# A selective-scan layer on one core: the order of the stage ahead of the scan, and who makes the scan's drive

## The chip, the cores and the metric

The kernel runs on one core of one Trainium2 chip. The metric is the device time of one execution in microseconds (us), lower is better; where several runs of a kernel were made, their median is given.

## The reference

The program is two transformer-like layers: cross attention, self attention and a mixture of experts, then cross attention, a Mamba block with a quantized feed-forward part, and a second mixture of experts, on 64 sequences of 32 tokens with 128 channels (T = 2048 tokens). The change touches the Mamba block alone, with 256 inner channels and 16 states:

```python
def mamba_block(x, in_proj_w, conv_w, conv_b, x_proj_w, dt_proj_w, dt_proj_b, A_log, D, out_proj_w):
    u, res = jnp.split(x @ in_proj_w.T, 2, axis=-1)
    u_c = ...                       # causal convolution over time, 4 taps, per channel, plus conv_b
    u = jax.nn.silu(jnp.transpose(u_c, (0, 2, 1)))
    x_dbl = u @ x_proj_w.T
    dt, Bm, Cm = jnp.split(x_dbl, [DT_RANK, DT_RANK + D_STATE], axis=-1)
    delta = jax.nn.softplus(dt @ dt_proj_w.T + dt_proj_b)
    A = -jnp.exp(A_log)
    deltaA = jnp.exp(delta[..., None] * A)
    deltaBu = delta[..., None] * Bm[:, :, None, :] * u[..., None]
    def step(h, inp):
        dA, dBu, Ct = inp
        h = dA * h + dBu
        return (h, jnp.einsum('bdn,bn->bd', h, Ct))
    ...
    y = jnp.transpose(ys, (1, 0, 2)) + u * D
    y = y * jax.nn.silu(res)
    return y @ out_proj_w.T
```

## The kernel before

Stages follow each other, each a block in which every engine has its own list of instructions, written out by hand; the order within a list is the order of the code, between lists only semaphores count. At the end of a block all engines meet. Two of these stages change.

**The input stage** (`ssm_in_stage`) holds channels in the partitions and tokens in the free dimension, in two halves of 128 channels (`h`) and four quarters of 512 tokens (`q`). TensorE projects (`project`), and for quarter 0 also does the convolution (`conv`, with taps folded into the weights); VectorE convolves the other quarters (its own `conv`), ScalarE applies Silu. Then `x_dbl` makes the rows dt, B and C of a quarter (TensorE), ScalarE copies them out (`x_rows`), VectorE makes the low part of the B and C rows (`rows_lo`), and TensorE makes the step sizes (`step_sizes`). The softplus of a step size z is max(z, 0) + log(1 + exp(-|z|)): ScalarE makes |z| and max(z, 0) (`z_parts`), the exponential (`exp`) and the logarithm (`log`). For small e = exp(-|z|) the logarithm is replaced by a polynomial: ScalarE makes a square (`square`) into `tiny`, VectorE two multiplications and a mask (`series`), and in `softplus` it picks the one or the other under the mask and adds max(z, 0). Last, `du` is the product of step size and u: GpSimd makes it for quarters 0 to 2, VectorE for quarter 3 (L1743). Silu of the second half of the projection gives `gate`: eight matmuls and eight ScalarE instructions at the end of both lists. `tiny` and `mask` have two buffers, so `square(q)` waits for `softplus(q-2)`. In between, VectorE quantizes the feed-forward weights (`wq`). Silu, Exp and Ln have tables of their own, and ScalarE loads one wherever its list changes from one to another.

**The scan stage** (`ssm_scan_stage`) goes through 64 steps i: four blocks k of 512 tokens (SBLK) by 16 states n; both channel halves go together, 1024 columns in an instruction. In a step TensorE spreads the rows B and C of the state over all partitions (`spread_b` into the PSUM bank `ss_b_ps`, `spread_c` into `ss_c_ps`, one bank each), ScalarE makes the decay exp(delta x a) (two instructions, L1829) and copies the C rows out of PSUM (`ss_c_rows`, L1836), VectorE makes the drive, du x B (L1849), and runs the scan (L1856), GpSimd multiplies the states with C (`ss_states_c`, L1888), and TensorE adds this up over the states in PSUM (`add_up`, L1806, two matmuls that the trace shows as four). `ss_decay`, `ss_drive`, `ss_states`, `ss_c_rows` and `ss_states_c` have two buffers each. TensorE's list in step i is `spread_c(i+1)`, `spread_b(i+2)`, `add_up(i-1)`; VectorE's is `drive(i+1)`, `scan(i)`. `spread_b` waits until the drive that read its bank is done, `spread_c` until the C rows are copied. After step n = 1 of a block VectorE finishes the block before (`finish`, L1863), for which `add_up` of the new block waits, and after n = 2 GpSimd multiplies it with the gate (L1882).

## Time and profile before

| | us |
|---|---|
| median of 3 runs | 1676.88 |
| these runs | 1670.65 to 1684.37 |
| the profiled execution | 1671.8 |
| its span, first to last instruction | 1670.0 |
| input stage, about | 1080.4 to 1150.0 |
| scan stage, about | 1150.0 to 1394 |

Busy over the whole span: TensorE (PE) 81%, VectorE (DVE) 66%, ScalarE (ACT) 52%, GpSimd (POOL) 51%. These are means over some fifteen stages that follow each other, so they say little of the two in question; the stage is read by its own window. The time outside the span is 1.8 us.

### The profile page before, as it was taken

The page shows a single profiled execution, that of the slowest core. Times are in us where ns is not written, and L with a number is a line of the kernel's source. Part 1 is how long each engine was busy: PE and PEld are TensorE (multiplying, and loading weights), DVE is VectorE, ACT ScalarE, POOL GpSimd, SP SyncE. Part 2 cuts the span into 40 slices and gives each one's busy share as a digit, 9 for nine tenths or more (in the row PEclk, how much of TensorE's full clock was granted, in tenths as well). Part 3 has the DMA queues.
Part 4 walks back from the last instruction along what each step waited for, and adds up shares of the span by engine and source line. Part 5 has one row for each costly group of instructions (what it writes and reads, how often), then busy time and mean ns, then how long its engine had stood idle before and what let it go on. Part 6 is the DMA issues. An engine that isn't in the chain of part 4 may idle for free. (4 is left out here: it accounts for less than half of the span.)

```text
span 1670.0 us, 28425 instructions
## 1 busy us (share of the span) xinstructions
PE 1347.4 (81%) x8143; PEld 1040.3 (62%) x8146; DVE 1109.9 (66%) x2438; ACT 868.8 (52%) x2065; POOL 852.8 (51%) x974
## 2 busy tenths in 40 slices
PE   5999999574883699999999999775887784637994
PEld 4888988463662599999999999521222233224663
DVE  5777775645336467677676676669999995864444
ACT  4777776441231366666666666565545554721221
POOL 4555554323764366566566566414666663024552
PEclk9999999586996699999999999876989998557998
DMA  3222221421112100000000000100000002020113
GB/s 81 66 67 63 66 66 42 82 78 42 45 43 64 48 22 23 19 18 21 18 18 21 18 21 5 47 0 1 0 1 0 0 0 101 1 76 24 38 38 91
DMA packets 91846, 61.60 MB, mean 37 GB/s; under 512 B 13299, under 2 KB 85881, under 8 KB 91762
## 3 DMA queue, kind: packets, MB, share of 16 engines
q1 hardware_dynamic: 86194, 51.12, 11.2%
q0 software_dynamic: 4992, 9.32, 2.1%
q8 instruction: 41, 0.67, 0.2%
q14 instruction: 43, 0.35, 0.1%
q10 hardware_dynamic: 576, 0.13, 0.0%
HBM read 43.71 MB, written 17.73 MB: 37 GB/s over the span
## 5 line engine op out<-in xcount | busy, mean ns | idle before, releaser
L633 POOL TENSOR_TENSOR x_probs<-x_probs,x_recip_den 128x578 f32<-128x578 f32 (+1 forms) x192 | 213.7, 1113 | 228.1 <-DVE x_recip_den L541 228.1
L1888 POOL TENSOR_TENSOR ss_states_c<-ss_states,ss_c_rows 128x1024 f32<-128x1024 f32 x64 | 151.3, 2365 | 85.8 <-DVE ss_states L1856 76.5
L1806 PE MATMUL ss_y_ps<-ss_states_c,all_ident 128*128 128x512 f32 x256 | 135.2, 653 | 44.8 <-POOL ss_states_c L1888 35.8
L310 PE MATMUL x_probs_T_ps<-all_ident,x_probs 128*96 128x128 f32 (+2 forms) x1152 | 159.1, 274 | 11.0 <-DVE x_probs_T_lo L560 4.2
L424 ACT ACTIVATE x_probs_T_hi<-x_probs_T_ps 97x768 fp32r<-97x768 f32 x128 | 103.9, 811 | 102.6 <-PE x_probs_T_ps L310 102.6
L560 DVE TENSOR_TENSOR x_probs_T_lo<-x_probs_T_ps,x_probs_T_hi 97x768 fp32r<-97x768 f32 x128 | 122.5, 957 | 49.8 <-ACT x_probs_T_hi L424 47.2
L310 PEld LDWEIGHTS x_probs_T_ps<-all_ident,x_probs 128*96 128x96 f32 (+2 forms) x1152 | 134.0, 136 | 26.3 <-issue 11.8
L1856 DVE TENSOR_TENSOR_SCAN ss_states<-ss_decay,ss_drive 128x1024 f32<-128x1024 f32 x64 | 146.0, 2282 | 0.0
L415 ACT ACTIVATE x_probs<-x_scores,x_neg_max 128x289 f32<-128x289 f32 x256 | 125.8, 500 | 4.5 <-DVE x_neg_max L534 3.0
L323 PE MATMUL x_values_ps<-x_probs_T_hi,x_ctx_rows_hi 96*128 96x256 f32 (+1 forms) x384 | 119.1, 310 | 1.2 <-DVE x_probs_T_lo L560 0.8
L275 PE MATMUL x_keys_T_ps<-all_QT,all_M 128*128 (+1 forms) x768 | 109.4, 288 | 13.0 <-PEq L735 6.6
L275 PEld LDWEIGHTS x_keys_T_ps<-all_QT,all_M 128*128 128x128 f32 x768 | 100.0, 201 | 16.1 <-issue 7.4
L1806 PEld LDWEIGHTS ss_y_ps<-ss_states_c,all_ident 128*128 128x128 f32 x256 | 45.8, 199 | 100.7 <-POOL ss_states_c L1888 54.0
L323 PE MATMUL x_values_ps<-x_probs_T_lo,x_ctx_rows_hi 96*128 96x256 f32 (+1 forms) x384 | 108.4, 282 | 0.0
L323 PE MATMUL x_values_ps<-x_probs_T_hi,x_ctx_rows_lo 96*128 96x256 f32 (+1 forms) x384 | 108.0, 281 | 0.0
L429 ACT ACTIVATE x_values_T<-x_values_ps 128x256 f32<-128x256 f32 x192 | 74.3, 387 | 58.0 <-PE x_values_ps L323 58.0
L323 PE MATMUL x_values_ps<-x_probs_T,x_ctx_rows 96*128 96x256 f32 (+1 forms) x384 | 97.3, 389 | 2.0 <-ACT all_O L434 1.4
L534 DVE TENSOR_REDUCE x_neg_max<-x_scores 128x2 f32<-128x578 f32 x128 | 94.5, 738 | 0.8 <-PE x_scores L292 0.8
L1829 ACT ACTIVATE ss_decay<-ssmi_delta,ssmw_a 128x496 f32<-128x496 f32 x128 | 81.6, 669 | 22.8 <-DVE ss_states L1856 22.8
L1849 DVE TENSOR_TENSOR ss_drive<-ssm_du,ss_b_ps 128x1024 f32<-128x1024 f32 x64 | 78.1, 1221 | 12.8 <-PE ss_b_ps L1789 6.3
L1836 ACT ACTIVATE ss_c_rows<-ss_c_ps 128x512 f32<-128x512 f32 x64 | 38.2, 596 | 90.1 <-POOL ss_states_c L1888 70.2
L292 PE MATMUL x_scores<-x_keys_T_hi,x_folded_q_hi 128*128 128x290 f32 x256 | 82.3, 322 | 0.5 <-ACT x_probs L415 0.5
(434 smaller groups left out, 3600.2 us busy)
## 6 DMA issues: line engine op xcount, KB each, us to landing
x_ctx_rows<-in_ctx SPq DMA_DIRECT2D x64, 96.0 KB
kv_a<-x_normed_rows SPq DMA_DIRECT2D x64, 96.0 KB
x_ctx_rows<-kv_a SPq DMA_DIRECT2D x64, 96.0 KB
moe1w_w_in_T<-in_moe_w_in_T SPq DMA_DIRECT2D x8, 512.0 KB, 6.9
x_ctx_rows<-in_ctx SPq DMA_DIRECT2D x64, 32.5 KB
kv_b<-x_normed_rows SPq DMA_DIRECT2D x64, 32.5 KB
x_ctx_rows<-kv_b SPq DMA_DIRECT2D x64, 32.5 KB
moe0w_w_in_T<-in_moe_w_in_T SPq DMA_DIRECT2D x8, 256.0 KB, 4.1
```

The lines of the kernel that those rows point to most:

```text
L275: last = pe.matmul(Hp[:, h * P:(h + 1) * P], w["M"][:, 4 * n + h, :], rhs, start=True, stop=True)
L292: last = pe.matmul(S[par(j)][:, r, 0:KW], lhsT, KT[b][:, i % 2, :], start=(n == 0), stop=(n == len(PAIRS) - 1))
L310: last = pe.transpose(Tp[0:rows[c], o // 512, o % 512:o % 512 + P], Pr[:, par(j), r, cols[c]:cols[c] + rows[c]], w["ident"][:])
L323: last = pe.matmul(Zp[:, 0:256], CV[a][0:rows[c], i % (NB if first else 4), c, :], PT[b][0:rows[c], par(j), c, :], start=(c == 0 and n == ...
L415: last = act.activation(Pr[:, par(j), r, :], src[:, r, 0:KEYS], ACT.Exp, bias=NM[:, par(j), r:r + 1], accum_out=DEN[:, par(j), r:r + 1])
L424: act.activation(PT[0][:, par(j)], src, ACT.Copy).then_inc(s_pt if first else s_phi, 1)
L534: dve.tensor_reduce(NM[:, par(j), :], src[:, :, 0:KEYS], AX.X, ALU.max, negate=True).then_inc(s_max, 1)
L560: dve.tensor_tensor(PT[1][:, par(j)], src, PT[0][:, par(j)], ALU.subtract).then_inc(s_pt, 1)
L633: pool.tensor_tensor(Pr[:, par(j)], Pr[:, par(j)], RD[:, par(j), :].rearrange("p (r o) -> p r o", o=1).to_broadcast([P, 2, KEYS]), ALU.mul ...
L1806: last = pe.matmul(Yp[:, h, :], w["ident"][:], HC[:, i % 2, h, :], start=(n == 0), stop=(n == NS - 1))
L1856: dve.tensor_tensor_scan(flat(H[:, i % 2]), flat(dA[:, i % 2]), flat(dB[:, i % 2]), 0.0, ALU.mult, ALU.add).then_inc(s_h, 1)
L1888: pool.tensor_tensor(HC[:, i % 2], H[:, i % 2], both(cs[:, i % 2, :]), ALU.mult).then_inc(s_hc, 1)
```

## The change

In the input stage: `gate(0)` to `gate(4)` of TensorE's list move up between projections and step sizes, and `gate(0)` to `gate(2)` of ScalarE's list move up in front of the first exponential; all squares come ahead of the logarithms, since `tiny` and `mask` now have a buffer for each quarter; the four logarithms, then five gates, and then a two-element exponential end ScalarE's list. VectorE makes all four `series`, then all four `softplus`, and makes `du` of every quarter itself; GpSimd's three products go. The matmul that sums the weights moves from the bank of the step sizes to a bank of the projection and behind `x_dbl(2)`, and the quantization waits for it there.

In the scan stage: the last quarter of each half's block, columns 384 to 511 (from DCOL on), goes to GpSimd. As GpSimd takes the B rows from SBUF, ScalarE copies these 128 columns out of the bank (`b_rows`, new, `ss_b_rows` with two buffers), two steps ahead; VectorE's drive waits for this copy in place of the matmul, and the scan waits for both parts of the drive.

```diff
-        tiny = sb("tiny", [P, 2, 2, NQ])
-        mask = sb("mask", [P, 2, 2, NQ], mybir.dt.uint8)
+        tiny = sb("tiny", [P, Q, 2, NQ])
+        mask = sb("mask", [P, Q, 2, NQ], mybir.dt.uint8)
...
                 def gate(n):
 
-                    if n == 0:
-                        pe.wait_ge(s_si, 8)
-                    wait(pe, s_g, n - 1)
+                    if n < 2:
+                        pe.wait_ge(s_si, 4)
+                    elif n in (4, 5):
+                        pe.wait_ge(s_dc, n + 1)
+                    else:
+                        pe.wait_ge(s_g, n - 1 if n < 4 else n - 3)
+                    if n == 5:
+                        pe.wait_ge(s_wr, 1)
                     m = 2 + n // Q
-                    pe.matmul(ub[:, 1 + n % 2, :], W[:, m * P:(m + 1) * P], w["QT"][:, quarter(n % Q)], start=True,
+                    pe.matmul(ub[:, GATE[n], :], W[:, m * P:(m + 1) * P], w["QT"][:, quarter(n % Q)], start=True,
                               stop=True).then_inc(s_gm, 1)
...
-                for q in range(Q - 1):
-                    pool.wait_ge(s_sp, q + 1)
-                    pool.tensor_tensor(v["du"][:, :, quarter(q)], v["delta"][:, :, quarter(q)],
-                                       v["u"][:, :, quarter(q)], ALU.mult)
                 clear(pool, old)
...
                     dve.tensor_tensor(delta, delta, v["du"][:, :, quarter(q)], ALU.add).then_inc(s_sp, 1)
+                    dve.wait_ge(s_sp, q + 1)
+                    dve.tensor_tensor(v["du"][:, :, quarter(q)], delta, v["u"][:, :, quarter(q)], ALU.mult)
...
+    DCOL = 3 * SBLK // 4
...
+        bs = sb("b_rows", [P, 2, SBLK - DCOL])
...
             @blk.scalar
             def _(act):
+                def b_rows(i):
+
+                    act.wait_ge(s_bm, i + 1)
+                    wait(act, s_dp, i - 1)
+                    act.activation(bs[:, i % 2, :], Bp[:, DCOL:], ACT.Copy).then_inc(s_b, 1)
+
+                b_rows(0)
+                b_rows(1)
                 act.wait_ge(s_z, 1)
...
                     act.activation(cs[:, i % 2, :], Cp[:], ACT.Copy).then_inc(s_c, 1)
+                    if i + 2 < NSTEP:
+                        b_rows(i + 2)
...
-                    dve.wait_ge(s_bm, i + 1)
+                    dve.wait_ge(s_b, i + 1)
                     wait(dve, s_h, i - 1)
-                    dve.tensor_tensor(dB[:, i % 2], v["du"][:, :, block(k)], both(Bp[:]), ALU.mult).then_inc(s_db, 1)
+                    dve.tensor_tensor(dB[:, i % 2, :, 0:DCOL], v["du"][:, :, k * SBLK:k * SBLK + DCOL],
+                                      both(Bp[:, 0:DCOL]), ALU.mult).then_inc(s_db, 1)
...
                     dve.wait_ge(s_db, i + 1)
+                    dve.wait_ge(s_dp, i + 1)
...
+                def drive(i):
+
+                    k, n = steps[i]
+                    pool.wait_ge(s_b, i + 1)
+                    wait(pool, s_h, i - 1)
+                    pool.tensor_tensor(dB[:, i % 2, :, DCOL:], v["du"][:, :, k * SBLK + DCOL:(k + 1) * SBLK],
+                                       both(bs[:, i % 2, :]), ALU.mult).then_inc(s_dp, 1)
+
+                drive(0)
                 for i, (k, n) in enumerate(steps):
+                    if i + 1 < NSTEP:
+                        drive(i + 1)
                     pool.wait_ge(s_c, i + 1)
                     pool.wait_ge(s_h, i + 1)
```

ScalarE's list at the end of the input stage and the start of the scan, before (`si_neg_abs<-si_neg_abs` is the exponential, `si_tiny` the square, `ssmi_delta` the logarithm, `ssmi_bc` and `si_x_dbl` the copies of `x_rows`):

```order
L1586 ACTIVATE si_neg_abs<-si_neg_abs 128x2x512
L1597 ACT_TABLE_LOAD
L1597 ACTIVATE ssmi_delta<-si_neg_abs 128x2x512 x2
L1592 ACTIVATE si_tiny<-si_neg_abs,si_third 128x1024
L1597 ACTIVATE ssmi_delta<-si_neg_abs 128x2x512
L1592 ACTIVATE si_tiny<-si_neg_abs,si_third 128x1024
L1597 ACTIVATE ssmi_delta<-si_neg_abs 128x2x512
L1647 ACT_TABLE_LOAD
L1647 ACTIVATE ssmi_gate<-si_u_ps 128x512 x8
```

and now:

```order
L1650 ACTIVATE ssmw_a<-ssmw_a 128x32
L1595 ACTIVATE si_tiny<-si_neg_abs,si_third 128x1024
L1600 ACT_TABLE_LOAD
L1600 ACTIVATE ssmi_delta<-si_neg_abs 128x2x512 x4
L1613 ACT_TABLE_LOAD
L1613 ACTIVATE ssmi_gate<-si_u_ps 128x512 x5
L1656 ACT_TABLE_LOAD
L1656 ACTIVATE si_abs_w<-ssmw_conv_b 128x2
```

The squares stand no longer between the logarithms, three gates are gone from the end, and the table of the scan's exponential is loaded here and no longer at the scan's first instruction. Of table loads there are five in both, from the first Silu to the scan.

VectorE's list at the end of the input stage, before:

```order
L1707 TENSOR_TENSOR ssmi_delta<-ssmi_delta,ssm_du 128x2x512
L1697 SCALAR_TENSOR_TENSOR si_tiny<-si_tiny,si_neg_abs 128x1024
L1698 TENSOR_SCALAR si_mask<-si_neg_abs 128x1024
L1699 SCALAR_TENSOR_TENSOR si_tiny<-si_tiny,si_neg_abs 128x1024
L1706 COPY_PREDICATED ssmi_delta<-si_mask,si_tiny 128x2x512
L1707 TENSOR_TENSOR ssmi_delta<-ssmi_delta,ssm_du 128x2x512
L1743 TENSOR_TENSOR ssm_du<-ssmi_delta,ssmi_u 128x2x512
```

and now, four times the same three in a row:

```order
L1703 SCALAR_TENSOR_TENSOR si_tiny<-si_tiny,si_neg_abs 128x1024
L1710 COPY_PREDICATED ssmi_delta<-si_mask,si_tiny 128x2x512
L1711 TENSOR_TENSOR ssmi_delta<-ssmi_delta,ssm_du 128x2x512
L1713 TENSOR_TENSOR ssm_du<-ssmi_delta,ssmi_u 128x2x512
L1710 COPY_PREDICATED ssmi_delta<-si_mask,si_tiny 128x2x512
```

GpSimd's list in the scan, which before held `ss_states_c` alone, one for each step, now reads:

```order
L1903 TENSOR_TENSOR ss_drive<-ssm_du,ss_b_rows 128x2x128 x2
L1913 TENSOR_TENSOR ss_states_c<-ss_states,ss_c_rows 128x1024
L1903 TENSOR_TENSOR ss_drive<-ssm_du,ss_b_rows 128x2x128
L1913 TENSOR_TENSOR ss_states_c<-ss_states,ss_c_rows 128x1024
L1903 TENSOR_TENSOR ss_drive<-ssm_du,ss_b_rows 128x2x128
```

and ScalarE's, with the new copy between the C rows and the next decay:

```order
L1839 ACTIVATE ss_decay<-ssmi_delta,ssmw_a 128x16x31 x2
L1846 ACTIVATE ss_c_rows<-ss_c_ps 128x512
L1830 ACTIVATE ss_b_rows<-ss_b_ps 128x128
L1839 ACTIVATE ss_decay<-ssmi_delta,ssmw_a 128x16x31 x2
L1846 ACTIVATE ss_c_rows<-ss_c_ps 128x512
```

## Rows read from the trace of the kernel before

**Rows 1.** Windows of both stages: span, busy time of each engine, granted clock, DMA

```profile
1080.40:1150.00 69.60, 44.71 (x78) 16.96 (x79) 55.34 (x65) 42.43 (x57) 19.66 (x9) 0.75 0.00 0
1150.00:1394.00 244.00, 190.59 (x384) 69.46 (x384) 224.05 (x137) 120.09 (x193) 160.47 (x68) 0.94 0.00 0
```

**Rows 2.** Timeline of the input stage, VectorE: start, us, line, [idle before <-releaser]

```profile
1111.03 1.23 DVE L1697 SCALAR_TENSOR_TENSOR si_tiny<-si_tiny,si_neg_abs 128x1024 f32<-128x1024 f32 x1 [0.60 <-ACT si_tiny L1592]
...
1120.04 0.69 DVE L1698 TENSOR_SCALAR si_mask<-si_neg_abs 128x1024 uint8<-128x1024 f32 x1
...
1126.19 1.30 DVE L1706 COPY_PREDICATED ssmi_delta<-si_mask,si_tiny 128x1024 f32<-128x1024 uint8 x1 [4.32 <-ACT ssmi_delta L1597]
...
1129.99 3.22 DVE L1707 TENSOR_TENSOR ssmi_delta<-ssmi_delta,ssm_du 128x1024 f32<-128x1024 f32 x1
...
1134.38 2.72 DVE L1698 TENSOR_SCALAR si_mask<-si_neg_abs 128x1024 uint8<-128x1024 f32 x1
...
1145.89 1.29 DVE L1706 COPY_PREDICATED ssmi_delta<-si_mask,si_tiny 128x1024 f32<-128x1024 uint8 x1
1147.22 1.23 DVE L1707 TENSOR_TENSOR ssmi_delta<-ssmi_delta,ssm_du 128x1024 f32<-128x1024 f32 x1
1148.48 1.22 DVE L1743 TENSOR_TENSOR ssm_du<-ssmi_delta,ssmi_u 128x1024 f32<-128x1024 f32 x1
```

**Rows 3.** The same timeline, GpSimd

```profile
1133.29 3.26 POOL L1666 TENSOR_TENSOR ssm_du<-ssmi_delta,ssmi_u 128x1024 f32<-128x1024 f32 x1 [1.16 <-DVE ssmi_delta L1707]
```

**Rows 4.** Groups of the input stage, ScalarE: busy us, mean ns of one

```profile
L1592 ACT ACTIVATE si_tiny<-si_neg_abs,si_third 128x1024 f32<-128x1024 f32 x4 | 4.6, 1144 | 4.2 <-DVE ssmi_delta L1707 4.2
...
L1586 ACT ACTIVATE si_neg_abs<-si_neg_abs 128x1024 f32<-128x1024 f32 x4 | 4.1, 1048 | 0.0
L1579 ACT ACTIVATE si_neg_abs<-si_z_ps 128x1024 f32<-128x1024 f32 x4 | 4.1, 1024 | 5.2 <-PE si_z_ps L1525 5.2
...
L1586 ACT ACT_TABLE_LOAD x1 | 1.3, 1283 | 0.0
```

**Rows 5.** Timeline of the input stage, TensorE, after it had waited

```profile
1109.14 3.78 PE L1525 MATMUL si_z_ps<-si_x_dbl,ssmw_dt_T 65*128 65x512 f32 x4 [4.71 <-ACT si_x_dbl L1573]
```

**Rows 6.** Timeline of one step of the scan, in its steady state: VectorE, ScalarE, GpSimd

```profile
1182.25 2.28 DVE L1856 TENSOR_TENSOR_SCAN ss_states<-ss_decay,ss_drive 128x1024 f32<-128x1024 f32 x1
...
1184.57 1.28 ACT L1829 ACTIVATE ss_decay<-ssmi_delta,ssmw_a 128x496 f32<-128x496 f32 x2 [0.38 <-DVE ss_states L1856]
1184.64 1.22 DVE L1849 TENSOR_TENSOR ss_drive<-ssm_du,ss_b_ps 128x1024 f32<-128x1024 f32 x1
1184.67 2.37 POOL L1888 TENSOR_TENSOR ss_states_c<-ss_states,ss_c_rows 128x1024 f32<-128x1024 f32 x1 [1.17 <-DVE ss_states L1856]
...
1185.78 2.28 DVE L1856 TENSOR_TENSOR_SCAN ss_states<-ss_decay,ss_drive 128x1024 f32<-128x1024 f32 x1
```

**Rows 7.** Timeline of the scan, TensorE alone, where it has work waiting

```profile
1282.42 1.98 PE L1806 MATMUL ss_y_ps<-ss_states_c,all_ident 128*128 128x512 f32 x4
1284.34 0.50 PE L1796 MATMUL ss_c_ps<-ssmi_bc,ssmi_sel 64*128 64x512 f32 x1
1284.68 0.39 PE L1789 MATMUL ss_b_ps<-ssmi_bc,ssmi_sel 64*128 64x512 f32 x1
```

**Rows 8.** Timeline of the first change of block in the scan

```profile
1217.61 3.78 PE L1806 MATMUL ss_y_ps<-ss_states_c,all_ident 128*128 128x512 f32 x4 [3.00 <-DVE ssm_du L1863]
...
1221.91 0.62 PE L1789 MATMUL ss_b_ps<-ssmi_bc,ssmi_sel 64*128 64x512 f32 x1
```

**Rows 9.** The scan's line: ns min/median/max, first and last start in us

```profile
L1856 DVE TENSOR_TENSOR_SCAN ss_states<-ss_decay,ss_drive x64: 2262/2283/2285, 1154.0 to 1383.2; 128x1024 f32<-128x1024 f32 x64
```

**Rows 10.** Groups of another stage, VectorE, 768 columns: busy us, mean ns

```profile
L560 DVE TENSOR_TENSOR x_probs_T_lo<-x_probs_T_ps,x_probs_T_hi 97x768 fp32r<-97x768 f32 x128 | 122.5, 957 | 49.8 <-ACT x_probs_T_hi L424 47.2
```

**Rows 11.** Groups of another stage, ScalarE, 128 columns

```profile
L1252 ACT ACTIVATE q_rows_T<-q_rows_T_ps 128x128 f32<-128x128 f32 x39 | 10.8, 278 | 58.1 <-PE q_rows_T_ps L1201 58.1
```

**Rows 12.** Groups of another stage, GpSimd, 256 columns

```profile
L655 POOL TENSOR_TENSOR x_ctx_rows<-x_ctx_rows,all_ln_w 96x256 f32<-96x256 f32 x64 | 47.0, 735 | 11.6 <-DMA x_ctx_rows<-kv_lat 11.6
```

More of the change, by code:

```diff
@@ L1490, in project @@
                     q, h = ORDER[n]
[L1491 to L1499 removed]
+                    wait(pe, s_dc, n - 1)
+                    pe.matmul(ub[:, PROJ[n], :], W[:, h * P:(h + 1) * P], w["QT"][:, quarter(q)], start=True,
                               stop=True).then_inc(s_pm, 1)
@@ L1543, in _ @@
                 conv(1)
+                project(3)
                 pe.wait_ge(s_one, 3)
-                pe.wait_ge(s_wsum, 3)
-                pe.matmul(zb[:, 0, 0:3], ones[:], wsum[:], start=True, stop=True).then_inc(s_wm, 1)
-                project(3)
                 x_dbl(0)
+                x_dbl(1)
                 project(4)
-                pe.wait_ge(s_wr, 1)
                 step_sizes(0)
-                x_dbl(1)
+                gate(0)
                 project(5)
                 step_sizes(1)
+                gate(1)
                 x_dbl(2)
+                pe.wait_ge(s_dc, 6)
+                pe.wait_ge(s_wsum, 3)
+                pe.matmul(ub[:, 2, 0:3], ones[:], wsum[:], start=True, stop=True).then_inc(s_wm, 1)
+                gate(2)
                 step_sizes(2)
+                gate(3)
                 x_dbl(3)
+                gate(4)
                 step_sizes(3)
-                for n in range(2 * Q):
+                for n in (5, 6, 7):
                     gate(n)
@@ L1590, in square @@
                     act.wait_ge(s_e, q + 1)
-                    wait(act, s_sp, q - 1)
-                    act.activation(tiny[:, q % 2], neg[:, :, quarter(q)], ACT.Square, bias=third[:, 0:1],
+                    act.activation(tiny[:, q], neg[:, :, quarter(q)], ACT.Square, bias=third[:, 0:1],
                                    scale=0.5).then_inc(s_sq, 1)
@@ L1617, in _ @@
                 x_rows(0)
+                x_rows(1)
                 act.wait_ge(s_dc, 4)
@@ L1620, in _ @@
                 z_parts(0)
-                x_rows(1)
+                gate(0)
                 act.wait_ge(s_dc, 5)
@@ L1624, in _ @@
                 z_parts(1)
+                gate(1)
                 act.wait_ge(s_dc, 6)
                 silu(3, 1)
+                x_rows(2)
+                gate(2)
                 exp(0)
-                exp(1)
-                x_rows(2)
-                act.activation(v["a"][:], v["a"][:], ACT.Exp).then_inc(s_a, 1)
                 act.wait_ge(s_one, 3)
                 square(0)
-                z_parts(2)
+                exp(1)
                 x_rows(3)
                 square(1)
+                z_parts(2)
                 exp(2)
+                square(2)
                 z_parts(3)
                 exp(3)
-                log(0)
-                log(1)
-                square(2)
-                log(2)
+                act.activation(v["a"][:], v["a"][:], ACT.Exp).then_inc(s_a, 1)
                 square(3)
-                log(3)
-                for n in range(2 * Q):
-                    act.wait_ge(s_gm, n + 1)
-                    act.activation(v["gate"][:, n // Q, quarter(n % Q)], ub[:, 1 + n % 2, :],
-                                   ACT.Silu).then_inc(s_g, 1)
+                for q in range(Q):
+                    log(q)
+                for n in range(3, 2 * Q):
+                    gate(n)
+                act.activation(junk[:, 0:2], cb[:], ACT.Exp)
             @block.gpsimd
@@ L1771, in both @@
         def both(x):
[L1773 removed]
+            return x.rearrange("p (o f) -> p o f", o=1).to_broadcast([P, 2, x.shape[1]])
         def flat(x):
```

56 lines of the change are left out of this document (22 added, 34 removed).

## Prediction

> **What bounds the kernel now.** I read the windows first, to see how much time is at stake: the input stage takes 69.6 us and the scan 244.0 us of a span of 1670.0 us [rows 1]; nothing else is touched. Busy shares say which engine each leans on: in the scan VectorE is busy 224.1 of 244.0 us, TensorE 190.6, GpSimd 160.5, ScalarE 120.1; in the input stage VectorE has 55.3 of 69.6 us. Then the timeline of a scan step, for the wait that ends last. From one scan's start to the next drive's is 1184.64 - 1182.25 = 2.39 us, from the drive's start to the next scan's 1185.78 - 1184.64 = 1.14, so a step is 3.53 us, and before neither instruction is there an idle note [rows 6]. VectorE bounds the step; GpSimd idles 1.17 us of it, and ScalarE's decays wait for it too. The scan's first and last start are 229.2 us apart [rows 9], where 62 steps of 3.53 and a last one of about 2.2 us (it has no drive) make 221.0: some 8.2 us go to the three changes of block.
>
> In the input stage the last instructions are VectorE's, up to 1148.48 + 1.22 = 1149.70 us [rows 2]. Two things make them late. One is an idle 4.32 us until the logarithms come from ScalarE. The other is instructions that are several times as long as their like: a mask of 1024 columns takes 0.69 us, then 2.72; the addition takes 1.23 us, once 3.22 [rows 2]. GpSimd's product runs from 1133.29 to 1136.55 [rows 3], and the mask that starts at 1134.38 ends at 1137.10, half a microsecond after it: they exclude each other. The product itself takes 3.26 us, where a GpSimd product of as many columns takes 2.37 [rows 3, 6].
>
> **Input stage, worked.** Removed: the three collisions, (3.22 - 1.23) + 2 x (2.72 - 0.69) = 6.05 us on VectorE. Added: `du` of quarters 0 to 2, 3 x 1.22 = 3.66 us, all of it on the path, as VectorE sets the end. Net -2.4 us. The rest depends on waits. What stands ahead of the first square on ScalarE hardly changes: three gates come in (an estimate of 0.6 us each), an exponential of 1.05 us, the small one of `a` and a wait for TensorE go; so I leave the first `series` at 1111.0, where it was [rows 2], give or take 1.5. From there ScalarE needs, up to the last square, three exponentials, three squares, two `z_parts` of 2 x 1.02, one `x_rows` of about 1.2 and 0.2 for `a`: 3.1 + 3.4 + 4.1 + 1.4 = 12.0 us, so the last square is ready at 1123.1 [rows 4]. VectorE needs 2 x 1.23 + 0.69 = 3.1 us for a `series`, and 1.6 us for the small things in between, so it is done with three of them at 1122 and waits 1 us. Fourth `series` until 1126.2; the first logarithm (1.28 us for the table, 1.04) is there at 1125.4, so the 4.32 us are gone. Then four times 1149.70 - 1145.89 = 3.81 us for pick, addition and product [rows 2] without a wait: end at 1141.4, against 1149.7. That is **-8.3 us**. GpSimd then does nothing beside VectorE. The moved gates cost nothing at the end: ScalarE's list ends near 1134, below VectorE's last 7 us, and the last table load, 1.28 us, which before stood at the scan's first decay, is hidden there too. The matmul of the weight sums holds up only the quantization (3.5 us, of which VectorE has room before 1111). Lower bound: the net work alone, -2.4 us, if every wait comes back; upper: -10.
>
> The one thing that could undo it is TensorE's clock. Before, it had waited 4.71 us when it began the step sizes at 1109.14, and these took 3.78 us [rows 5], as the same count of `add_up` matmuls does in the slow stretches of the scan, against 1.98 in the others [rows 7, 8]: the 1.2 GHz level and the 2.4. With gates between the step sizes its list has no gap of more than about a microsecond in that place, so I take full clock. At half clock the last `z_parts` comes some 3.5 us later and the stage gains 5 us.
>
> **Scan, worked.** VectorE's drive falls from 1024 to 768 columns. A VectorE product with 768 columns and one operand in PSUM takes 0.96 us [rows 10] against 1.22 [rows 6]; the start of the scan follows 0.27 us earlier, and the step is 3.53 - 0.27 = 3.26 us. Over 62 steps: -16.5 us, if nothing else ends last. So the other chains:
>
> GpSimd: product with C 2.37 us [rows 6], plus a product of 256 columns. The nearest row takes 0.74 us [rows 12]. Together 3.1 us of 3.26: it fits, with 0.15 us a step to spare.
>
> ScalarE: decays 1.28, C rows 0.60, new copy 0.28 [rows 6, 11]: 2.2 us. Its work fits, but it is now in a ring. The copy of B rows i+2 stands in its list ahead of decay i+1, and needs `spread_b(i+2)`, which on TensorE stands behind `add_up(i-2)` and `spread_c(i+1)`. With the spacings of TensorE at work, 1284.34 - 1282.42 = 1.92 us for `add_up`, 0.34 for `spread_c`, 0.39 for `spread_b` [rows 7]: from GpSimd's end of step i-2 to scan i+1 are 0.05 + 1.92 + 0.34 + 0.39 + 0.05 + 0.2 + 1.28 = 4.2 us, then 2.4 for the scan with its hand-over [rows 6] and 2.4 for GpSimd: 9.0 us for three steps, 3.0 a step. That is below 3.26 by 0.26. The small copy, which looks like 0.28 us of a half idle engine, has eaten most of the room. VectorE's new wait for it does not bite: the copy is ready 1 us ahead of the drive.
>
> At the changes of block this ring shows. `add_up` waits there for `finish`, TensorE idles 3.00 us, and does its next in 3.78 us [rows 8]. `spread_b` ends at 1221.91 + 0.62; before, a drive and the scan followed it, now a copy and two decays, 0.4 us more; and the following step is bound by TensorE as long as its clock is at half. I work out 1 to 2 us more for each change of block, **+3.8** for the three. At the start of the stage the copies stand ahead of the first decay, with TensorE at half clock: +0.5 for the first scan and +1.3 for the steps until the clock rises. Sum: -16.5 + 3.8 + 1.8 = -10.9, call it **-11.3** with the table load that the first decay no longer waits for. Bounds: -16.5 if the block changes cost no more than before; -4 if GpSimd or the ring sets 3.4 us.
>
> In the Trainium skill, SBUF — State Buffer, section Who interferes with whom, says that a VectorE instruction with two SBUF inputs contends with a GpSimd instruction that reads SBUF, and one with at most one SBUF input outside the two-port modes does not. The collisions of the input stage agree with it, and in the scan, where each VectorE instruction has one operand in PSUM, 2.28 and 1.22 us beside a running GpSimd product agree too. By it the new GpSimd part collides with nothing; were it otherwise, a collision of 0.7 us a step would turn the scan's gain into a loss of 30 us.
>
> **Total.** -8.3 - 11.3 = -19.6, call it -20 us: from the profiled execution's 1671.8 us to 1652. That execution lies near the lower end of the runs (median 1676.88, a spread of 13.7); against the median the same difference gives **1657 us**, 1.2% less. What a measurement of this kernel can tell from no change is about 1%, 16.8 us.
>
> **Rivals.**
> (a) GpSimd becomes the bound. For: 3.1 of 3.26 us, and the same engine's 0.74 us is of a plain operand, not one repeated over the halves. Against: it works from SBUF in order and overlaps starts. If its small product takes 1.0 us, the step is 3.4: 62 x 0.13 = 8 us of the gain go, 1665. The Trainium skill, GPSIMD Engine Reference, section Engine selection, advises against this move: elementwise work belongs to VectorE, as GpSimd is about twice as slow for two inputs. The trace agrees (2.37 against 1.22 us); it decides only if GpSimd has no idle time.
> (b) The ring of copy, TensorE and decay becomes the bound: each hand-over 0.1 us dearer than I took, over the six of the ring, gives 0.2 us a step and 3.25; 0.2 dearer each gives 3.4, 1665 again, and the changes of block cost 2 us more each: 1670.
> (c) Slower. TensorE stays at its lower level for more of the scan. There `add_up` takes 3.78 us and a spread about 0.6 [rows 8], so TensorE alone needs 4.9 us a step and sets it, whatever the drive costs: 1.6 us more than 3.26. What could bring it is the ring: at the changes of block TensorE waits longer ahead of each spread, and a wait is what stood before each slow stretch [rows 5, 8]. From 12 more such steps on, 20 us are gone; with 20 of the 64 it is 1657 + 33 = 1690. Against: the granted clock was 0.94 over the stage [rows 1], and with shorter steps TensorE gets busier, not idler.
> (d) The input stage stays at half clock or ScalarE is later than worked: -5 instead of -8.3, 1660.
>
> **How the numbers follow.** My forecast holds with 0.60, (a) 0.12, (b) 0.12, (c) 0.06, (d) 0.10. The predicted time is the forecast's. The forecast spans 1650 to 1664 with the bounds of the unknown costs and the spread of a median; reaching to (a), (d) and half of (b) gives 1647 to 1671. For faster by over 1% the forecast lies 3 us beyond the bound, so a good share of it falls inside: 0.8 of the forecast and a third of (d), 0.1 of the rest: 0.55. Slower by over 1%: 0.05. Within 1%: 0.40.
>
> **What would show it.** In the changed kernel's trace: no VectorE mask above 0.7 us and no GpSimd work in the input stage, whose end lies 8 us earlier; TensorE's step sizes all near 1.98 us; a scan step of 3.26 us without an idle note on VectorE, the drive at 0.95 us, GpSimd idle about 0.15 us a step; more idle VectorE time at the three changes of block. I am wrong if VectorE waits in the steady state, for GpSimd's part (a) or for the decay (b), or if the granted clock of the scan falls (c).

## The result and the profile after

The changed kernel took 1651.72 us (median of 4 runs, 1649.27 to 1660.05), the kernel before 1678.66 us (4 runs of the same comparison): ratio 0.9865, 95% interval [0.9833, 0.9897]. Measured once more beside other kernels it was 1655.98 against 1674.36 us, ratio 0.9875 [0.9842, 0.9908]. The forecast was 1657 us, 1.2% less; both intervals exclude no change.

The profiled execution took 1650.01 us against 1671.8, its span 1648.2 against 1670.0. The windows of the two stages, with the columns of [rows 1]:

```profile
1080.00:1142.80 62.80, 39.97 (x79) 15.60 (x78) 53.05 (x68) 43.82 (x59) 9.91 (x6) 0.74 0.00 0
1142.80:1372.00 229.20, 174.32 (x384) 63.97 (x384) 207.91 (x137) 125.49 (x256) 204.02 (x132) 0.96 0.00 0
```

GpSimd's busy time in the scan rose from 160.5 to 204.0 us, VectorE's fell from 224.1 to 207.9. Counted exactly, from the start of the first projection on TensorE to the clearing of the decay buffer, and from there to the next stage's first instruction on VectorE, the input stage fell from 69.6 to 62.1 us and the scan from 244.3 to 229.0: -7.5 and -15.2 us. The remaining +0.9 of the -21.8 us lies in stages that the change doesn't touch.

The input stage on VectorE, which answers to [rows 2]:

```profile
1111.49 1.23 DVE L1701 SCALAR_TENSOR_TENSOR si_tiny<-si_tiny,si_neg_abs 128x1024 f32<-128x1024 f32 x1 [2.01 <-ACT si_tiny L1595]
...
1124.03 0.18 DVE L1741 TENSOR_SCALAR ssmw_a<-ssmw_a 128x32 f32<-128x32 f32 x1 [1.78 <-ACT ssmw_a L1650]
1124.65 1.23 DVE L1701 SCALAR_TENSOR_TENSOR si_tiny<-si_tiny,si_neg_abs 128x1024 f32<-128x1024 f32 x1 [0.44 <-ACT si_tiny L1595]
1125.92 0.69 DVE L1702 TENSOR_SCALAR si_mask<-si_neg_abs 128x1024 uint8<-128x1024 f32 x1
...
1127.78 1.30 DVE L1710 COPY_PREDICATED ssmi_delta<-si_mask,si_tiny 128x1024 f32<-128x1024 uint8 x1
1129.12 1.23 DVE L1711 TENSOR_TENSOR ssmi_delta<-ssmi_delta,ssm_du 128x1024 f32<-128x1024 f32 x1
1130.38 1.23 DVE L1713 TENSOR_TENSOR ssm_du<-ssmi_delta,ssmi_u 128x1024 f32<-128x1024 f32 x1
...
1141.56 1.23 DVE L1713 TENSOR_TENSOR ssm_du<-ssmi_delta,ssmi_u 128x1024 f32<-128x1024 f32 x1
```

No mask is above 0.7 us, no addition above 1.23, and the long wait for the logarithms is gone. From 1127.78 to 1142.79 VectorE runs four times pick, addition and product without a wait, 3.75 us each. But the last square is ready at 1124.65, not at 1123.1 as worked. Of that 0.54 us is only that this stage began later (1081.03 against 1080.49); 1.0 us is real. TensorE shows why (answers to [rows 5]; the first row is of the stage's beginning):

```profile
1082.87 4.05 PE L1501 MATMUL si_u_ps<-all_QT,si_tap_w 128*128 128x512 f32 x8
...
1106.66 1.98 PE L1519 MATMUL si_z_ps<-si_x_dbl,ssmw_dt_T 65*128 65x512 f32 x4
...
1116.77 3.75 PE L1519 MATMUL si_z_ps<-si_x_dbl,ssmw_dt_T 65*128 65x512 f32 x4 [4.70 <-ACT ssm_du L1584]
```

The third step sizes take 1.98 us, the 2.4 GHz level. The fourth wait 4.70 us for ScalarE to empty the bank of the third (`z_parts(2)`), and then take 3.75 us, the 1.2 GHz level.

The scan's steady step, which answers to [rows 6]:

```profile
1184.30 2.28 DVE L1870 TENSOR_TENSOR_SCAN ss_states<-ss_decay,ss_drive 128x1024 f32<-128x1024 f32 x1
1185.48 1.27 ACT L1839 ACTIVATE ss_decay<-ssmi_delta,ssmw_a 128x496 f32<-128x496 f32 x2
1185.77 0.74 POOL L1903 TENSOR_TENSOR ss_drive<-ssm_du,ss_b_rows 128x256 f32<-128x256 f32 x1
...
1186.69 0.95 DVE L1861 TENSOR_TENSOR ss_drive<-ssm_du,ss_b_ps 128x768 f32<-128x768 f32 x1
1186.72 2.37 POOL L1913 TENSOR_TENSOR ss_states_c<-ss_states,ss_c_rows 128x1024 f32<-128x1024 f32 x1 [0.21 <-DVE ss_states L1870]
1187.56 2.28 DVE L1870 TENSOR_TENSOR_SCAN ss_states<-ss_decay,ss_drive 128x1024 f32<-128x1024 f32 x1
...
1188.56 0.28 ACT L1830 ACTIVATE ss_b_rows<-ss_b_ps 128x128 f32<-128x128 f32 x1 [1.30 <-PE ss_b_ps L1791]
```

The step is 1187.56 - 1184.30 = 3.26 us. VectorE has no idle note; GpSimd still idles 0.21 us. The decay that ends at 1186.75 is 0.8 us ahead of the scan.

A change of block, which answers to [rows 8]:

```profile
1206.05 1.38 DVE L1877 SCALAR_TENSOR_TENSOR ssm_du<-ssmi_u,ssmw_D,ss_y_ps 128x512 f32<-128x512 f32 x2
...
1207.49 3.40 PE L1808 MATMUL ss_y_ps<-ss_states_c,all_ident 128*128 128x512 f32 x4 [2.67 <-DVE ssm_du L1877]
...
1211.58 0.28 ACT L1830 ACTIVATE ss_b_rows<-ss_b_ps 128x128 f32<-128x128 f32 x1 [4.77 <-PE ss_b_ps L1791]
1211.75 1.27 ACT L1839 ACTIVATE ss_decay<-ssmi_delta,ssmw_a 128x496 f32<-128x496 f32 x2
1211.89 0.96 DVE L1861 TENSOR_TENSOR ss_drive<-ssm_du,ss_b_ps 128x768 f32<-128x768 f32 x1 [1.39 <-ACT ss_b_rows L1830]
1213.05 2.29 DVE L1870 TENSOR_TENSOR_SCAN ss_states<-ss_decay,ss_drive 128x1024 f32<-128x1024 f32 x1 [0.21 <-ACT ss_decay L1839]
```

Here the ring shows as it was drawn: finish, then `add_up`, then the spread, then the small copy, then the drive, each waiting for the one ahead. The waits view of the whole scan (us in total, times, longest; a wait of 0.4 us for the stage's start is left out):

```profile
DVE ssm_du L1877 <- PE ss_y_ps L1808: 4.5, 1, 4.5
DVE ss_drive L1861 <- ACT ss_b_rows L1830: 4.3, 4, 1.4
DVE ss_states L1870 <- POOL ss_drive L1903: 2.7, 3, 1.2
DVE ss_states L1870 <- ACT ss_decay L1839: 0.6, 3, 0.2
```

The 4.5 us stand behind the last scan. The third row is not the ring: it is GpSimd, which multiplies the finished block with the gate once in each change and makes its part of the drive behind that. The second change of block, where TensorE isn't late:

```profile
1268.19 2.38 POOL L1896 TENSOR_TENSOR ssm_du<-ssm_du,ssmi_gate 128x1024 f32<-128x1024 f32 x1
1270.51 0.76 POOL L1903 TENSOR_TENSOR ss_drive<-ssm_du,ss_b_rows 128x256 f32<-128x256 f32 x1
...
1271.46 2.29 DVE L1870 TENSOR_TENSOR_SCAN ss_states<-ss_decay,ss_drive 128x1024 f32<-128x1024 f32 x1 [1.22 <-POOL ss_drive L1903]
```

This step takes 4.57 us, and its like in the third change 4.56: 1.3 us each over 3.26. In the kernel before, no scan waits for GpSimd there. So rival (a) is true in these two steps, and the prediction has no term for it.

### The profile page after: what moved, and what is told of

Read it like the earlier page. It is cut to its first block and busy times, and to the rows that moved or that the text cites. A ratio compares the mean times of both kernels' runs of the same rounds, so it can differ in the third digit from the quotient of the medians.

```text
span 1648.2 us, 28741 instructions
## 1 busy us (share of the span) xinstructions
PE 1325.9 (80%) x8146; PEld 1034.2 (63%) x8146; DVE 1091.0 (66%) x2441; ACT 874.6 (53%) x2130; POOL 886.7 (54%) x1035
## 3 DMA queue, kind: packets, MB, share of 16 engines
q1 hardware_dynamic: 86194, 51.12, 11.3%
## 5 line engine op out<-in xcount | busy, mean ns | idle before, releaser
L310 PE MATMUL x_probs_T_ps<-all_ident,x_probs 128*96 128x128 f32 (+2 forms) x1152 | 159.7, 275 | 11.3 <-POOL x_probs L633 4.3
L1808 PE MATMUL ss_y_ps<-ss_states_c,all_ident 128*128 128x512 f32 x256 | 130.0, 631 | 44.7 <-POOL ss_states_c L1913 36.9
L1913 POOL TENSOR_TENSOR ss_states_c<-ss_states,ss_c_rows 128x1024 f32<-128x1024 f32 x64 | 151.5, 2368 | 18.6 <-DVE ss_states L1870 16.3
L553 DVE TENSOR_TENSOR x_folded_q_lo<-x_keys_T_ps,x_folded_q_hi 128x512 fp32r<-128x512 f32 x64 | 43.9, 686 | 54.7 <-ACT x_folded_q_hi L405 54.6
L1208 PE MATMUL moe_hidden_ps<-moe1w_w_in_T,moe_rows_T 128*128 x156 | 76.7, 615 | 3.9 <-ACT moe_rows_T L1252 3.4
```

Of the source, the lines that this page charges most:

```text
L310: last = pe.transpose(Tp[0:rows[c], o // 512, o % 512:o % 512 + P], Pr[:, par(j), r, cols[c]:cols[c] + rows[c]], w["ident"][:])
L1208: last = pe.matmul(Hb[n][j % 2][:], XT[:, j % 2, :], W1[:, bass.ds(expert[j], 1), n, :].rearrange("p e f -> p (e f)"), start=True, stop=True)
L1808: last = pe.matmul(Yp[:, h, :], w["ident"][:], HC[:, i % 2, h, :], start=(n == 0), stop=(n == NS - 1))
L1913: pool.tensor_tensor(HC[:, i % 2], H[:, i % 2], both(cs[:, i % 2, :]), ALU.mult).then_inc(s_hc, 1)
```

## Experiments

Stage lengths in us, cut at the instructions named above; "taps" is the time of TensorE's first eight tap-weight matmuls, which tells how far into the stage its clock stayed at the low level: 3.54 where it is high all along, 4.05 in both first profiles (granted clock 0.50 from 1082 to 1084 in the changed kernel's, 0.98 in the next 2 us), 5.2 to 5.4 where it is low for most of them.

| kernel | taps | input stage | step | scan | ratio to before, 95% interval |
|---|---|---|---|---|---|
| before | 4.05 | 69.6 | 3.53 | 244.3 | |
| before_again | 5.36 | 72.4 | 3.53 | 244.1 | |
| changed | 4.05 | 62.1 | 3.26 | 229.0 | 0.9865 [0.9833, 0.9897] |
| after_again | 5.39 | 63.5 | 3.26 | 233.1 | 0.9875 [0.9842, 0.9908] |
| stage_only | 5.23 | 63.3 | 3.53 | 244.7 | 0.9950 [0.9933, 0.9966] |
| scan_only | 5.27 | 72.3 | 3.26 | 234.4 | 0.9933 [0.9917, 0.9948] |
| pool_du | 4.15 | 64.4 | 3.26 | 233.2 | 0.9900 [0.9878, 0.9922] |
| scan_half | 5.18 | 63.3 | 3.54 | 246.9 | 0.9964 [0.9947, 0.9980] |
| copy_whole | 4.03 | 62.1 | 3.26 | 235.1 | 0.9896 [0.9861, 0.9932] |
| finish_early | 5.32 | 63.4 | 3.26 | 232.5 | 0.9899 [0.9871, 0.9928] |
| z_early | 3.54 | 60.2 | 3.26 | 230.8 | 0.9878 [0.9845, 0.9911] |
| share_352 | 5.30 | 63.4 | 3.19 | 228.9 | 0.9855 [0.9824, 0.9887] |
| combined | 3.54 | 60.2 | 3.26 | 237.0 | 0.9907 [0.9873, 0.9940] |
| z_and_share | 4.18 | 61.3 | 3.19 | 227.9 | 0.9862 [0.9833, 0.9892] |

**Each half alone.** stage_only has the new input stage and the old scan function; scan_only the reverse.

> The input stage of the change with the scan of before. My theory, that both halves of the change pay on their own: input stage 7 to 8 us shorter, scan as before but for the table load at its start, total 7 to 8 us less than before, ratio 0.9955. Rival, that the gain is the scan's alone and what the stage gains is given back at the scan's start: total within 2 us of before.

> The scan of the change with the input stage of before. My theory: VectorE's step falls from 3.53 to 3.26 us, total 13 to 15 us less than before, ratio 0.991 to 0.992, so that this and the stage alone add up to the whole change. Rival, that the halves lean on each other (clock or tables at the start of the scan): the sum of both alone misses the whole by over 4 us.

Both gains are there alone: the input stage 63.3 against 72.4 us at like taps (-9.1), the scan 234.4 against 244.1 (-9.7). Of whole runs, stage_only was expected at 0.9955 and came at 0.9950; scan_only was expected 13 to 15 us below the kernel before and came 9.9 below (0.9933), a miss: its changes of block are all slow (below) and its scan starts late. Together the halves give 18.8 us by the stages, where after_again is 19.9 below before_again.

In scan_only the first scan starts 5.79 us after the stage's beginning, against 4.36 in the changed kernel: there the first decay waits for its table load (1.28 us) behind the two small copies, which the new input stage takes ahead. In the old scan the same load was hidden: 3.99 us with it (before) and 3.99 without (stage_only). So moving the load gains nothing over the kernel before, where the prediction counts 0.4 us; it saves 1.4 us that the new scan would lose without the new input stage.

**The collisions.** pool_du gives GpSimd the first three products back:

```diff
+                for q in range(Q - 1):                      # GpSimd
+                    pool.wait_ge(s_sp, q + 1)
+                    pool.tensor_tensor(v["du"][:, :, quarter(q)], ...)
...
-                    dve.wait_ge(s_sp, q + 1)                # VectorE, every q
+                    if q == Q - 1:
+                        dve.wait_ge(s_sp, q + 1)
```

> The whole change, but GpSimd makes du of quarters 0 to 2 again, VectorE only that of quarter 3. If GpSimd and VectorE exclude each other when both read two operands from SBUF, each addition beside a product is about 2 us longer (3.2 in place of 1.23 us), and the input stage gains nothing over the changed kernel: 3 x 1.22 us come off VectorE and about 3 x 2 go on, so 1 to 3 us longer. If the exclusion was no cost of its own, the stage is 3.7 us shorter than the changed kernel's.

Timeline of VectorE and GpSimd in its input stage:

```profile
1133.02 1.29 DVE L1714 COPY_PREDICATED ssmi_delta<-si_mask,si_tiny 128x1024 f32<-128x1024 uint8 x1
1133.26 3.23 POOL L1674 TENSOR_TENSOR ssm_du<-ssmi_delta,ssmi_u 128x1024 f32<-128x1024 f32 x1 [39.37 <-DVE ssmi_delta L1715]
...
1134.34 3.22 DVE L1715 TENSOR_TENSOR ssmi_delta<-ssmi_delta,ssm_du 128x1024 f32<-128x1024 f32 x1
```

The addition takes 3.22 us beside the product (1.23 without), and the product 3.23 where one of as many columns takes 2.37 in the scan. It happens all three times. The stage is 64.4 us against 62.1 at about the same taps: 2.3 us, which is (3.22 - 1.23) x 3 - 3 x 1.23: that these two exclude each other is shown. The Trainium skill, SBUF — State Buffer, section Who interferes with whom, names this pair, a VectorE instruction with two SBUF inputs beside a GpSimd instruction that reads SBUF; the trace agrees, 3.22 against 1.23 us.

The times read as if each waited for the other in turn. The product starts inside VectorE's pick (1133.02 to 1134.31) and ends at 1136.49, 2.18 us after it; the addition ends at 1137.56, 1.07 us after the product. In the kernel before two of the three collisions were of masks, 2.72 against 0.69 us; in pool_du all masks stand ahead of the products, so for them the only evidence is that kernel's own rows.

**GpSimd's share.** scan_half has `DCOL = SBLK // 2`, share_352 has `DCOL = 352`, in place of 384 of 512.

> The whole change with DCOL at half of the block, so GpSimd makes half of the drive. If GpSimd's own time bounds the step from there on, a step is 2.31 + 1.26 = 3.6 us and the total is some 20 us above the changed kernel, near 1672. If the ring of copy, spread and decay is what bounds the steps, a step stays near 3.26. If only VectorE counts it falls to 3.0 us and the total to 1635.

> The changed kernel with GpSimd's part of each drive at 160 of 512 columns a half instead of 128. It tests which engine has how much room: VectorE's drive falls from 768 to 704 columns, by 0.065 us, GpSimd's small product grows from 256 to 320 columns, by 0.13 us (from 0.74 to 0.87), so GpSimd needs 3.18 us and VectorE 3.19. If VectorE alone bounds the changed scan and GpSimd's 0.21 us of idle time is real room, the step is 3.19 to 3.21 us and the scan 3 to 4 us shorter. Rival: GpSimd or the ring of copy, TensorE and decay is already within 0.05 us of the bound: the step stays 3.24 to 3.30 us with idle notes on VectorE ahead of the scan, and nothing is gained. If the drive of GpSimd grows by more than 0.2 us the step gets longer.

A step of scan_half, GpSimd and VectorE:

```profile
1191.80 1.37 POOL L1903 TENSOR_TENSOR ss_drive<-ssm_du,ss_b_rows 128x512 f32<-128x512 f32 x1
...
1192.22 0.69 DVE L1861 TENSOR_TENSOR ss_drive<-ssm_du,ss_b_ps 128x512 f32<-128x512 f32 x1
...
1193.03 2.45 POOL L1913 TENSOR_TENSOR ss_states_c<-ss_states,ss_c_rows 128x1024 f32<-128x1024 f32 x1
1193.36 2.29 DVE L1870 TENSOR_TENSOR_SCAN ss_states<-ss_decay,ss_drive 128x1024 f32<-128x1024 f32 x1 [0.46 <-POOL ss_drive L1903]
```

and of share_352:

```profile
1189.09 2.28 DVE L1870 TENSOR_TENSOR_SCAN ss_states<-ss_decay,ss_drive 128x1024 f32<-128x1024 f32 x1
...
1190.62 0.89 POOL L1903 TENSOR_TENSOR ss_drive<-ssm_du,ss_b_rows 128x320 f32<-128x320 f32 x1
...
1191.47 0.89 DVE L1861 TENSOR_TENSOR ss_drive<-ssm_du,ss_b_ps 128x704 f32<-128x704 f32 x1
1191.50 2.37 POOL L1913 TENSOR_TENSOR ss_states_c<-ss_states,ss_c_rows 128x1024 f32<-128x1024 f32 x1
...
1192.28 2.28 DVE L1870 TENSOR_TENSOR_SCAN ss_states<-ss_decay,ss_drive 128x1024 f32<-128x1024 f32 x1
```

With half of the drive GpSimd is the bound: VectorE waits 0.46 us a step for it, the step is 3.54 us and all of the scan's gain is gone. That is rival (a), at the place where it becomes true. With 160 columns the step is 3.19 us, as expected, and now neither engine has an idle note: this is the balance. Its scan of 228.9 us is 4.2 us shorter than that of after_again, at changes of block that are slow in both, and no shorter than the 229.0 of the first profile; the whole run (0.9855) can't be told from the changed kernel's. The Trainium skill, GPSIMD Engine Reference, section Engine selection, speaks against elementwise work there; the runs show where that begins to hold: GpSimd's 0.74 us are free as long as it idles, its 1.37 us aren't.

**The room in the ring.** copy_whole lets ScalarE copy all 512 columns of the B rows (`Bp[:]` for `Bp[:, DCOL:]`).

> The changed kernel, with ScalarE copying all 512 columns of the B rows at each step instead of the 128 that GpSimd needs: a copy of 128 columns takes 0.28 us, one of 512 takes 0.58, so 0.3 us are added to the ring of copy, TensorE and decay and to ScalarE's list, and nothing else. It tests how much room the ring has, which I had worked out as 0.26 us a step (0.78 over its three steps). If so, the steady step stays 3.26 us, the copy still stands ahead of the drive, and only the changes of block and the first steps get about 0.3 us each dearer: scan 1 to 2 us longer than the changed kernel's 229 to 233. Rival: the ring is nearer to the bound, since its hand-overs are dearer than I took them: the step grows to 3.3 to 3.5 us with idle notes of VectorE that name the copy or the decay, scan 5 to 15 us longer.

```profile
1188.86 2.28 DVE L1870 TENSOR_TENSOR_SCAN ss_states<-ss_decay,ss_drive 128x1024 f32<-128x1024 f32 x1
1189.87 0.60 ACT L1830 ACTIVATE ss_b_rows<-ss_b_ps 128x512 f32<-128x512 f32 x1 [0.98 <-PE ss_b_ps L1791]
...
1190.36 1.27 ACT L1839 ACTIVATE ss_decay<-ssmi_delta,ssmw_a 128x496 f32<-128x496 f32 x2
...
1191.25 0.95 DVE L1861 TENSOR_TENSOR ss_drive<-ssm_du,ss_b_ps 128x768 f32<-128x768 f32 x1
...
1192.12 2.28 DVE L1870 TENSOR_TENSOR_SCAN ss_states<-ss_decay,ss_drive 128x1024 f32<-128x1024 f32 x1
```

The step stays 3.26 us with a copy twice as long; only ScalarE's wait shrinks, from 1.30 to 0.98 us. For the steady step rival (b) falls: the ring has room for 0.3 us more. Elsewhere it has less. The scan of 235.1 us is 2.0 us longer than that of after_again, but 6.1 longer than the first profile's, whose three changes of block cost the same (8.3 us): the first scan starts 0.65 us later, the first four steps cost 2.7 us more, and two steps in the middle of a block take 4.28 and 4.84 us. How much of this is the copy's stays open: in z_early, without it, the first four steps cost 1.8 us more than in the first profile, too.

**The changes of block.** finish_early moves one line on VectorE:

```diff
                         drive(i + 1)
-                    scan(i)
                     if n == 1 and k > 0:
                         finish(k - 1)
+                    scan(i)
```

> The changed kernel with one line moved: at a change of block VectorE adds up the finished block (finish) ahead of the second scan of the new block, not behind it. Question: do the changes of block cost what they do because TensorE idles there for finish and then runs at half clock (my reason for the +3.8 us)? If so, the first add_up of a new block comes about 1.9 us earlier, TensorE's idle time there falls from 2.7 to 3.0 us to about 1, the add_up behind it takes about 2 us instead of 3.4 to 3.8, and each change of block costs 1 to 2 us less: stage of the scan 3 to 6 us shorter than the changed kernel's (against 229 to 234 us in the runs so far), ratio to the kernel before about 0.983 to 0.986. Rival: finish itself then waits on VectorE for the last add_up of the block, VectorE idles as long as TensorE did, and the stage stays as long, or the changes cost what they do for the 1.1 us of finish on VectorE and the longer ring, and nothing is gained: within 1 us. The steady step stays 3.26 us by both.

> The changed kernel with the two moves together: finish ahead of the second scan of a new block, and z_parts(2) ahead of the second exponential. If both mechanisms hold they add, since they lie in different stages: 4 to 7 us below the changed kernel, ratio to the kernel before 0.982 to 0.985. If only the scan's part holds 3 to 6 us; if neither, the changed kernel's own ratio of 0.9865 within 0.002.

A change of block in finish_early:

```profile
1210.85 1.41 DVE L1877 SCALAR_TENSOR_TENSOR ssm_du<-ssmi_u,ssmw_D,ss_y_ps 128x512 f32<-128x512 f32 x2 [0.26 <-PE ss_y_ps L1808]
...
1212.31 1.98 PE L1808 MATMUL ss_y_ps<-ss_states_c,all_ident 128*128 128x512 f32 x4 [0.84 <-DVE ssm_du L1877]
...
1215.57 0.49 PE L1791 MATMUL ss_b_ps<-ssmi_bc,ssmi_sel 64*128 64x512 f32 x1 [0.84 <-DVE ss_drive L1861]
...
1217.00 3.08 PE L1808 MATMUL ss_y_ps<-ss_states_c,all_ident 128*128 128x512 f32 x4 [0.94 <-POOL ss_states_c L1913]
```

TensorE's wait for finish does fall, from 2.67 to 0.84 us, and its next `add_up` takes 1.98 us. But the scan behind finish is late, so are the next drive and GpSimd, and TensorE waits for these instead, 0.84 and 0.94 us; the slow `add_up` comes one step later. The scan is 232.5 us, within 1 us of after_again's 233.1. Nothing gained: my theory of the gain was wrong, the rival right. GpSimd has its share in this: in the step of 4.72 us that follows, VectorE waits 0.60 us for the copy and 0.88 us for GpSimd's part of the drive, again behind the product with the gate. In combined the same order came with two slow stretches in the middle of blocks (steps of 4.40 and 4.44, then 4.28 and 4.55 us), scan 237.0, ratio 0.9907, outside even what was expected without any gain. Ahead of each, TensorE had waited 2.66 us for GpSimd, behind the product with the gate, and then fell to the low level; the slow pair in copy_whole stands behind a wait of 2.04 us for the same. The changed kernel's first profile has such a wait of 2.66 us too and kept the high level, so the wait alone doesn't decide it.

**How far executions differ.**

> The changed kernel itself once more, profiled and timed beside the version that joins the two gains. It shows how far its stages vary from execution to execution. Expected: ratio 0.984 to 0.990, input stage 62 to 63.5 us (the longer ones where TensorE is at its lower level at the stage's beginning), scan 229 to 233.5 us with a step of 3.26; what varies is the three changes of block and the first steps, which cost 9 us over the steady step in the changed kernel's first profile and 13 in that of the kernel with GpSimd's products put back. If the second profile shows 9 again, the 13 belonged to that edit.

> The kernel before once more, for its profile: the two profiles of its scan's code so far show 244.3 and 244.7 us, the profiles of the changed scan 229.0 to 233.2. If the long profiles of the changed scan come from its longer ring at the changes of block, the scan of before stays within 1 us of 244.5 in a third execution, with 8 to 9 us for the changes of block over a step of 3.53; if the chip's clock alone makes the difference, this scan can be 4 us longer too. The input stage: 69.6 us, or about 72 in an execution where TensorE is at its lower level at its beginning.

First and last start of the scan instruction, changed kernel, then after_again (min/median/max in ns):

```profile
L1870 DVE TENSOR_TENSOR_SCAN ss_states<-ss_decay,ss_drive x64: 2281/2282/2291, 1147.5 to 1361.2; 128x1024 f32<-128x1024 f32 x64
```
```profile
L1870 DVE TENSOR_TENSOR_SCAN ss_states<-ss_decay,ss_drive x64: 2281/2283/2291, 1150.8 to 1368.5; 128x1024 f32<-128x1024 f32 x64
```

The same kernel, the same step, and 213.7 against 217.7 us. The difference is TensorE's level at the changes of block; the second change in the changed kernel's first profile, and in after_again:

```profile
1262.74 1.98 PE L1808 MATMUL ss_y_ps<-ss_states_c,all_ident 128*128 128x512 f32 x4 [2.68 <-DVE ssm_du L1877]
```
```profile
1266.82 3.78 PE L1808 MATMUL ss_y_ps<-ss_states_c,all_ident 128*128 128x512 f32 x4 [2.68 <-DVE ssm_du L1877]
```

After the same wait of 2.68 us it runs once at 2.4 GHz and once at 1.2. In the first profile two of three changes kept the high level; in after_again none did, as none did in before or before_again. Over the steady step, start and changes of block cost 9.2 us in the first profile and 13.3 in after_again. In the kernel before it is 8.4 and 8.3, with two steps of 3.88 us in the middle of blocks: its scan is 244.1 to 244.7 us in three profiles. Six profiles have the step of 3.26 us and the changed kernel's order at the changes of block: in the first, copy_whole and z_early the second and third change kept the high level, in after_again, scan_only and pool_du none did. So the gain of the scan is 15 us in one execution and 11 in another, and neither is the rare case.

**The missed wait.** z_early, on ScalarE (`square(3)` also goes ahead of the exponential of `a`, and VectorE's `series(3)` ahead of its negation):

```diff
                 square(0)
-                exp(1)
+                z_parts(2)
                 x_rows(3)
+                exp(1)
                 square(1)
-                z_parts(2)
```

z_and_share has this and `DCOL = 352`.

> The changed kernel with ScalarE's order in the input stage changed: z_parts(2) ahead of the second exponential, x_rows(3) with it, and series(3) ahead of the small negation on VectorE. It tests the wait that my prediction had left out: step_sizes(3) on TensorE waits for the bank that z_parts(2) reads, idles 4.7 us and then takes 3.75 us instead of 1.98. If that wait is what costs the last square its 1.5 us, TensorE's idle time ahead of step_sizes(3) falls below 2 us, it takes about 2 us, and the input stage ends about 1 us earlier: 61 us against 62.1 (or, in an execution where the clock is low from the start, against 63.3 to 64.4). Rival: ScalarE's work is what sets the last square, and the order of it changes nothing or delays the second square: the stage within 0.5 us or longer. In whole runs at most 0.1%.

> The two edits that gained, together: z_parts(2) ahead of the second exponential (input stage 60.2 us against 62.1 to 63.4), and 160 of 512 columns for GpSimd (step 3.19 against 3.26). They lie in different stages, so they should add: input stage 60.2, scan 227 to 229 us, 5 to 6 us below the changed kernel in the same chip's runs, ratio to the kernel before 0.983 to 0.985. Rival: the earlier input stage only shifts the clock's level into the scan's first steps and changes of block, which eat it: within 2 us of the changed kernel.

TensorE's last step sizes, in z_early and in z_and_share:

```profile
1119.21 2.04 PE L1519 MATMUL si_z_ps<-si_x_dbl,ssmw_dt_T 65*128 65x512 f32 x4 [1.72 <-ACT si_x_dbl L1577]
```
```profile
1120.29 2.70 PE L1519 MATMUL si_z_ps<-si_x_dbl,ssmw_dt_T 65*128 65x512 f32 x4 [1.73 <-ACT si_x_dbl L1577]
```

The wait falls from 4.70 to 1.72 us, and the matmuls take 2.04 instead of 3.75 us. The stage is 60.2 us; in z_and_share, at taps like the changed kernel's, it is 61.3. From VectorE's first `series` to its first pick are 16.30 us in the changed kernel and 15.34 in z_early, 15.35 in z_and_share; the other 1.0 us of z_early lies ahead of that, where its clock was high from the start. So the three moves together are worth 1 us; how much of it is the small ones' wasn't taken apart. z_and_share has the shortest two stages of all, 289.2 us against 291.1 and 296.6 of the two profiles of the changed kernel; its runs (1652.89 us, beside 1655.98 of the changed kernel on the same chip, 3.1 less where 5 to 6 were expected) don't separate the two.

## Why the prediction was right, step by step

- **Collisions, du, waits in the input stage** (-8.3): measured -7.5 at equal taps (changed against before), -8.9 at low ones (after_again against before_again). For the net -2.4 us of the collisions pool_du shows the mechanism: it loses 2.3, though with three additions, where the kernel before had one addition and two masks. The rest, some 5 us of waits, is read from the traces (the wait of 4.32 us is gone); no run takes it back by itself.
- **"TensorE's step sizes all near 1.98 us"** was wrong for the last of them. I looked for gaps only where gates fill them; what I left out is that the fourth step sizes share their bank with `z_parts(2)`. Counted from the stage's start, the last square was 1.0 us later than worked and the stage 0.8 us longer. Rival (d), half clock, came true at this one place and at a third of its price.
- **The step** (3.26): right to 0.01. The drive took 954 ns for 0.96, GpSimd's part 745 for 0.74, its idle time 0.21 for 0.15.
- **Start of the scan** (+1.8): first scan 0.37 us later, the third step dearer by 0.9 (first profile) or 1.5: +1.3 to +1.9. In z_early two steps were slow there, +3.1.
- **Changes of block** (+3.8): right in after_again, mis-sized in the first profile. The kernel before spends 7.7 us on the three (the 8.2 us read in the prediction include two steps of 3.88 us in the middle of blocks); after_again 11.7, +4.0; the first profile 8.3, +0.6. The term depends on TensorE's level, for which I had taken the low one each time. Of the 8.3 us, 2.6 are the two steps behind GpSimd's product with the gate, for which the prediction has no term.
- **Sum of the scan** (-11.3): -15.2 in the first profile, -11.0 in after_again (against before_again). The sum of both stages is -22.7 and -19.9, against -20 forecast. That after_again meets it so closely is in part luck: the input stage gained 0.6 us more than worked there, the scan 0.3 less.
- **Rivals.** (a) is real: in the steady step it begins somewhere between 160 and 256 columns, and behind the gate's product it holds already at 128; (b) refuted by copy_whole for the steady step (its price for 0.1 us a hand-over should read 3.2 us a step, not 3.25); (c) did not come: the granted clock of the scan was 0.96 against 0.94, in after_again 0.93.
- The prediction says that the collisions of the input stage agree with the Trainium skill, SBUF — State Buffer, section Who interferes with whom. For the addition they do. The masks have one SBUF input and fall under it only in a two-port mode; no run here shows their mode, only that 1024 columns take 0.69 us alone and 2.72 beside a product.
- What stays open: why the level after the same wait differs between executions, whether a second pair of banks for `y`, which would take finish out of TensorE's way, pays, and whether a later product with the gate does. Neither change was tried.

## What to carry to other kernels

Work given to a half idle engine is free up to its idle time and no further: work out the balance (here 352 to 160 columns), look for idle notes on both sides, look also at the steps in which that engine has something else to do (here the product with the gate, 1.3 us each time), and ask first whether the two engines may run at once: 2 us were lost to each pair that couldn't. For every instruction on TensorE read which bank it writes and who must have read it: that wait can cost both the idle time and the slower matmuls behind it.
